# Doubled query and key operands of an attention: copied by VectorE and ScalarE from one load, or stored twice and loaded by the DMA

## The chip, the cores and the metric

The kernel runs on one core of a Trainium2 chip. The metric is the device time of one execution in microseconds (us). One core has the engines TensorE (PE), VectorE (DVE), ScalarE (ACT), GpSimd (POOL) and SyncE (SP); SP does no arithmetic here and issues most of the DMA transfers. The transfers themselves are carried out by the core's 16 DMA engines.

## The reference

Two blocks are computed, each with a residual: a cross-attention with 16 heads of 16 columns, and a transformer block with 16 heads of 64 columns and a mixture of experts behind it. The change touches the queries and keys of both attentions' inner loop, and how those of the second one travel. All is float32; B = 4 batches, S = 512 tokens, D = 256.

```python
x = x + xattn(layernorm(x), ctx, ctx)        # first attention: H=16, Dh=16, causal
x = x + ffn(layernorm(x))                    # holds the second attention
# inside ffn:
xn = rmsnorm(x, gamma1)
q, k, v = (xn @ w + b).reshape(b, s, 16, 64)  # for q, k and v
q, k = rope(q, theta), rope(k, theta)
attn = softmax(where(causal, q @ k.T / 8, -inf));  ctx = attn @ v
attn_out = ctx @ o_w + o_b + xn
an = rmsnorm(attn_out, gamma2)
out = shared_mlp(an) + top3_of_31_experts(an) + an + attn_out
```

## The kernel before

The program is a row of stages with a barrier of all engines between them: `project1` (q, k, v of the first attention), `attention(two=False)`, `project2` (output projection, norms, q, k, v and rotary embedding of the second attention), `attention(two=True)`, `mix`, `route`, `experts`, `combine`. Each stage is written as one in-order program for each engine, and semaphores order the engines against each other. Nothing is planned or scheduled by a compiler: what stands first in an engine's program is issued first, and an engine that waits holds up all that stands behind.

**What the doubled operands are.** TensorE multiplies in a format (fp32r) that keeps fewer bits than float32. The second attention therefore splits each q and k into a high part, rounded to that format, and a low part, the rest. Of one head it needs `qa` = [q high; q low] (128 partitions x 512), `ka` = [k high; k high] (128 x 512), `qm` = [q high; a row for the maximum] (65 rows) and `km` = [k low; ones] (64 rows that change). A score is the sum of two matmuls, `qa` by `ka` (L609, L617) and `qm` by `km` (L610, L619).

**How they come about before.** `project2` works in 32 units; a unit is 4 heads of q or of k. TensorE fills two banks `ub`, VectorE makes four products `prod` (L1158), GpSimd adds them into `rot` (L1087, a ring of four), and SP stores the two halves of the unit to the DRAM tensor `qs2` or `ks2` (L934). A destination of such a store is 4 heads x 32 rows x 512; every row is 2 KB. After each second unit SP stores 512 KB of values `vs2` (L939). (`project1` stores its q and k in the form 8 heads x 16 rows x 512, L162.) In the second attention SP loads 64 rows of q and 64 rows of k of each head into `raw` (L447, L448; a ring of four). ACT copies k high and q high out of it (L723, L724), DVE q high and k high (L782, L783) and subtracts for the two low parts (L785, L787).

**The loop over the 64 heads** is a software pipeline in which step r holds the scores of head r (PE L609, L610), the row maxima of head r (DVE L772), the transposition of the maxima of head r-1 (PE L694, ACT L744), the shifted scores of head r-2 (PE L617, L619), their exponentials (ACT L732) and masks (POOL L575), and the product with the values for head r-6 (PE L626). Of a quad of four heads SP issues first the loads of the four heads, then the stores of an older quad's output `o2` (L477) and sums, then the load of values (L460) and two loads of expert weights `w1` (L469), all on one queue. The maxima go to `mx` and DVE copies them to `mxr` (L803) in both attentions.

Of the kernel before, what the change touches and what calls it, by code (L numbers as in the profile page):

```python
# [8 lines left out]
F32 = mybir.dt.float32  # L9
# [32 lines left out]

KCOL = [0, 512, 1024, 896]
# [306 lines left out]
def attention(nc, c, t, two):  # L350
# [18 lines left out]
    NLOAD = 2 if two else 3  # L369
# [4 lines left out]
    SLOTS = 4 if two else 8  # L374
    OUTS = 2 if two else 1
    with a.stack:
        raw = a.sb("raw", [P, 4, S]) if two else None
# [5 lines left out]
        keep_q = a.sb("keep_q", [P, 1]) if two else None  # L383
# [3 lines left out]
        junk = a.sb("junk", [P, SB, S], BF16)  # L387
        mx = a.sb("mx", [P, 2, SB])
# [4 lines left out]
        ssb = a.sb("ssb", [P, 2, S]) if two else None  # L393
# [11 lines left out]
        rows_set, masked, summed, split_dve, split_act = (a.sem(n) for n in ("rows_set", "masked", "summed", "split_dve", "split_act"))  # L405
        set_up, scored, reduced, maxed, turned, row_set, st_done, exp_done = (a.sem(n) for n in (
            "set_up", "scored", "reduced", "maxed", "turned", "row_set", "st_done", "exp_done"))
# [29 lines left out]
        def _(sp):  # L437
            def load_stacks(it, j):

                for r in range(4 * j, 4 * j + 4):  # L440
                    if two:

                        ge(sp, split_dve, it, 32, 4 * (r - 3))
                        sp.nop(nofuse=True)
                        ge(sp, split_act, it, 16, 2 * (r - 3))
                        sp.nop(nofuse=True)
                        sp.dma_start(raw[0:D2, r % 4, :], stacks_q[8 * it + r]).then_inc(loaded[r], 16)  # L447
                        sp.dma_start(raw[D2:P, r % 4, :], stacks_k[8 * it + r]).then_inc(loaded[r], 16)  # L448
# [24 lines left out]
            def store_quad(it, j):  # L473
# [4 lines left out]
                if two:  # L478
                    ge(sp, s_copied, it, 2, j + 1)
                    sp.dma_start(sums_d[2 * it + j], ssb[0:P:32, j % 2, :]).then_inc(s_stored[j % 2], 16)  # L480
# [24 lines left out]
            def inputs_stored(batches):  # L505

                if two:
                    for i in range(4):
                        sp.wait_ge(c.u_out[i], 32 * 2 * batches)
# [9 lines left out]
            if not two:  # L519
# [13 lines left out]
            if two:  # L533
                for i in range(2):
                    sp.wait_ge(c.resid_out[i], 16 * 2 * B // 2)
# [22 lines left out]
        def _(pool):  # L558

            if two:  # L560
                pool.memset(qm[KR:ROWS, :, :].bitcast(F32), 0.0).then_inc(set_up, 1)
                pool.wait_ge(set_up, 1)
                pool.memset(keep_q[:, :], 0.0).then_inc(set_up, 1)
                pool.memset(ones[:, :], 1.0).then_inc(set_up, 1)
                pool.wait_ge(set_up, 3)
                pool.memset(keep_q[0:D2, :], 1.0).then_inc(set_up, 1)
# [37 lines left out]
        def _(pe):  # L604
# [26 lines left out]
            def step(it, r):  # L631
# [58 lines left out]
                if mid:  # L690
                    ge(pe, maxed, it, 8, r)
# [25 lines left out]
        def _(act):  # L717
            def split(it, r):

                sl = r % SLOTS  # L720
                act.wait_ge(loaded[r % 8], 16 * NLOAD * (it + r // 8 + 1))
                ge(act, st_done, it, 24, 3 * (r - 4) + 3)
                act.activation(ka[0:D2, sl, :], raw[D2:P, r % 4, :], ACT.Copy).then_inc(split_act, 1)  # L723
                act.activation(qm[0:KR + 1, sl, :], raw[0:KR + 1, r % 4, :], ACT.Identity, scale=keep_q[0:KR + 1, 0:1])\  # L724
                   .then_inc(split_act, 1)

            def step(it, r):
# [6 lines left out]
                if two and there(it, r + 1):  # L734
                    split(it, r + 1)
# [16 lines left out]
                if p % (4 // OUTS) == 4 // OUTS - 1 and there(it, p):  # L752
# [4 lines left out]
                    if two and n % 2 == 1:  # L757
                        n = n // 2
                        ge(act, s_stored[n % 2], it, 16, 16 * (n // 2))
                        act.activation(ssb[:, n % 2, :], sums[:, :], ACT.Copy).then_inc(s_copied, 1)  # L760
# [1203 lines left out]
```

## Time and profile before

| | us |
|---|---|
| median of 3 runs | 1365.74 (1361.62 to 1381.8) |
| the profiled execution | 1350.47 |
| its span, first to last instruction | 1348.8 |
| `project2`, its loop over the units | about 343 to 550 |
| second attention | about 550 to 912 |

The profiled execution is 15.3 us below the median. Its span is 1.7 us shorter than its own time.

### The profile page before, as it was taken

To read this page: it belongs to the slowest core of one execution; us is meant where nothing else is said; L and a number is where in the kernel's file an instruction comes from. 1 tells how busy PE (TensorE), PEld (TensorE's weight loads), DVE (VectorE), ACT (ScalarE), POOL (GpSimd) and SP (SyncE) were. 2 spreads that over 40 slices of the span, in tenths; PEclk is the share of its full clock that TensorE was granted. 3 is DMA by queue.
4 is the path that set the end of the run, shared out by engine and by line. 5 is a ranking of instruction groups with operands and counts; after the bars stand their busy time and mean duration, and the time that the engine had idled before them with its cause. 6 is when DMAs were issued, how large, how long until landed. Compare 5 with 4: busy or idle time off the path is not lost. (4 is left out here: it accounts for less than half of the span.)

```text
span 1348.8 us, 23783 instructions
## 1 busy us (share of the span) xinstructions
PE 1040.6 (77%) x5894; PEld 739.8 (55%) x5895; DVE 830.8 (62%) x2258; ACT 564.5 (42%) x1143; POOL 657.1 (49%) x965
## 2 busy tenths in 40 slices
PE   4855899972997986289999999995688458999841
PEld 2424555531775764166656566553566247999720
DVE  7634677768564654499999999960233583444344
ACT  1224788853122020267776777650122203555400
POOL 3002333335562643067776777772642036666476
PEclk8976999985998998589999999997799758999955
DMA  5654744451543444325433434337796303444444
GB/s 155 181 194 135 186 112 114 107 128 38 170 154 138 160 151 145 117 82 135 150 109 128 138 101 144 107 121 203 202 259 204 107 0 110 131 133 131 107 126 121
DMA packets 177277, 183.26 MB, mean 136 GB/s; under 512 B 62914, under 2 KB 127201, under 8 KB 177218
## 3 DMA queue, kind: packets, MB, share of 16 engines
q1 hardware_dynamic: 157010, 150.79, 37.3%
q0 software_dynamic: 6048, 16.52, 5.1%
q10 hardware_dynamic: 14160, 15.26, 3.8%
q8 instruction: 25, 0.41, 0.1%
q14 instruction: 34, 0.28, 0.1%
HBM read 110.98 MB, written 71.40 MB: 135 GB/s over the span
## 5 line engine op out<-in xcount | busy, mean ns | idle before, releaser
L772 DVE CUSTOM_DVE_ANT_0 a_junk<-a_sc,keep_mask_qk 128x512 bf16<-128x512 f32 (+3 forms) x512 | 230.8, 488 | 76.7 <-PE a_sc L610 68.8
L575 POOL TENSOR_SCALAR_AFFINE_SELECT a_probs<-a_probs 128x128 f32<-128x128 f32 (+1 forms) x384 | 164.0, 431 | 216.0 <-ACT a_probs L732 214.5
L732 ACT ACTIVATE a_probs<-a_st 128x512 f32<-128x512 f32 (+1 forms) x384 | 193.8, 523 | 91.9 <-PE a_st L619 88.8
L626 PE MATMUL a_ob<-a_probs,a_vals 128*32 128x512 f32 (+7 forms) x1024 | 146.4, 463 | 3.2 <-POOL a_probs L575 2.4
L1087 POOL TENSOR_TENSOR rope_rot<-p_prod 128x512 f32<-128x512 f32 x64 | 81.2, 1289 | 118.1 <-DVE p_prod L1158 82.9
L609 PE MATMUL a_sc<-a_ka,a_qa 128*128 128x512 f32 (+3 forms) x256 | 88.6, 356 | 60.6 <-DVE a_km L787 29.1
L1705 POOL DMA_INDIRECT ex_xg<-an,ex_idc x78 | 77.9, 998 | 58.7 <-issue 50.3
L1777 DVE COPY ex_w<-keep_w 128x514 f32 x78 | 38.6, 495 | 91.3 <-ACT ex_hid L1761 82.3
L1385 PE MATMUL mx_op<-keep_ow,mx_oT 128*128 128x256 f32 x256 | 67.3, 422 | 35.1 <-POOL mx_oT L1405 33.6
L609 PEld LDWEIGHTS a_sc<-a_ka,a_qa 128*128 128x128 f32 x256 | 50.1, 196 | 72.1 <-issue 30.5
L619 PE MATMUL a_st<-a_qm,a_km 128*128 128x512 f32 (+3 forms) x256 | 86.6, 340 | 0.0
L593 POOL TENSOR_TENSOR a_part<-a_part,a_probs 128x256 f32<-128x256 f32 (+1 forms) x128 | 81.6, 638 | 10.0
L1737 PE MATMUL ex_hb<-ex_xT,ex_w 128*128 128x128 f32 x624 | 84.1, 279 | 0.0
L617 PE MATMUL a_st<-a_qa,a_ka 128*128 128x512 f32 (+3 forms) x256 | 83.4, 326 | 0.4 <-ACT a_qm L744 0.4
L610 PE MATMUL a_sc<-rope_km,rope_qm 128*128 128x512 f32 (+3 forms) x256 | 66.3, 342 | 22.1 <-DMA rope_qm<-rope_zero 21.8
L983 ACT ACTIVATE rope_vout<-p_vb 128x512 f32<-128x512 f32 x32 | 18.8, 598 | 151.3 <-DMA vs<-rope_vout 112.5
L619 PE MATMUL a_st<-rope_qm,rope_km 128*128 128x512 f32 (+3 forms) x256 | 72.3, 355 | 12.0 <-DMA a_vals<-vs 8.6
L1746 PE MATMUL ex_yb<-keep_w,ex_hid 128*128 x312 | 80.6, 381 | 0.0
L1385 PEld LDWEIGHTS mx_op<-keep_ow,mx_oT 128*128 128x128 f32 x256 | 52.8, 211 | 47.2 <-POOL mx_oT L1405 26.0
L610 PE MATMUL a_sc<-a_km,a_qm 128*128 128x512 f32 (+3 forms) x256 | 78.0, 330 | 0.0
L1737 PEld LDWEIGHTS ex_hb<-ex_xT,ex_w 128*128 128x128 f32 x624 | 77.6, 195 | 0.1
L619 PEld LDWEIGHTS a_st<-a_qm,a_km 128*128 128x128 f32 x256 | 49.2, 192 | 48.9 <-issue 43.1
(259 smaller groups left out, 2359.5 us busy)
## 6 DMA issues: line engine op xcount, KB each, us to landing
ks<-rope_rot SPq DMA_DIRECT2D x56, 256.0 KB
qs<-rope_rot SPq DMA_DIRECT2D x56, 256.0 KB
o<-a_osb SPq DMA_DIRECT2D x48, 256.0 KB, 2.6
ye<-ex_y SPq DMA_DIRECT2D x78, 128.0 KB
vs<-rope_vout SPq DMA_DIRECT2D x16, 512.0 KB, 12.3
a_raw<-qs SPq DMA_DIRECT2D x64, 128.0 KB
a_raw<-ks SPq DMA_DIRECT2D x64, 128.0 KB
a_vals<-vs SPq DMA_DIRECT2D x16, 512.0 KB, 4.0
```

The source lines that it names most:

```text
L575: return pool.affine_select(out=cols, in_=cols, compare_op=ALU.is_ge, fill=0.0, base=0, pattern=[[0, cols.shape[1]], [1, P]], channel_mult ...
L593: pool.tensor_tensor(rest, rest, probs[:, h % 8, KCOL[kb]:KCOL[kb] + KLEN[kb]], ALU.add)\
L609: pe.matmul(out, qa[:, sl, q], ka[:, sl, k], start=True, stop=False)
L610: return pe.matmul(out, qm[:, sl, q], km[:, sl, k], start=not two, stop=True)
L617: pe.matmul(out, ka[:, sl, k], qa[:, sl, q], start=True, stop=False)
L619: return pe.matmul(out, km[:, sl, k], qm[:, sl, q], start=not two, stop=True)
L626: mm = pe.matmul(ob[M * hh:M * hh + M, P * kb:S], vals[:, n % 2, kb, hq, :], probs[:, (4 * n + hq) % 8, KCOL[kb]:KCOL[kb] + KLEN[kb]], sta ...
L732: act.activation(probs[:, h % 8, lo:hi], st[:, lo:hi], ACT.Exp).then_inc(exp_done, 1)
L772: return dve.tensor_tensor_reduce(out=junk[:, qb, 0:n], in0=src, in1=c.mask_qk[:, S - n:S], scale=1.0, scalar=-3e38, op0=ALU.add, op1=ALU. ...
L1087: pool.tensor_tensor(rot[:, u % ROT, half, :], prod[:, u % 2, 2 * half, :], prod[:, u % 2, 2 * half + 1, :], op)\
L1385: mm = pe.matmul(op[i // 2][:, D * (i % 2):D * (i % 2) + D], oT[:, g % RING, P * i:P * i + P], ow[:, m, :], start=(m == 0 and i % 2 == 0), ...
L1737: mm = pe.matmul(hb[n % 2][:, P * m:P * m + P], w1[:, n % 2, FF * k + P * m:FF * k + P * m + P], xT[:, n % 2, k, :], start=(k == 0), stop= ...
```

## The change

`project2` now splits q and k itself. ACT copies each half of `rot` into `roth` (the high part), DVE subtracts it from `rot` (the low part), and SP stores both, four stores a unit where there were two. The tensor `qs2` has 129 rows a head (low, high, and a row of zeros written once), `ks2` has 128 (high, low). In the second attention four loads a head bring `qa`, `qm`, `ka` and `km` straight into place; `ka` reads the 64 rows of k high twice, by an access pattern whose first dimension is 2 with a step of nothing. `raw`, its copies on ACT and DVE, and their semaphores are gone, and `qa`, `ka`, `qm`, `km` have eight slots for four. SP waits for the memset of `qm` before the first load. In both attentions the maxima are written to `mxr` directly, and PE's transposition waits for `reduced`. To make room, `prod` lies over `wqkv`, and `x1` and `xn` belong to `project2` alone, which is why SP waits for their stores at its end.

```diff
 load_stacks, second attention:
-                        ge(sp, split_dve, it, 32, 4 * (r - 3))
-                        sp.nop(nofuse=True)
-                        ge(sp, split_act, it, 16, 2 * (r - 3))
-                        sp.nop(nofuse=True)
-                        sp.dma_start(raw[0:D2, r % 4, :], stacks_q[8 * it + r]).then_inc(loaded[r], 16)
-                        sp.dma_start(raw[D2:P, r % 4, :], stacks_k[8 * it + r]).then_inc(loaded[r], 16)
+                        ge(sp, st_done, it, 24, 3 * (r - SLOTS) + 3)
+                        head_q, head_k = stacks_q[8 * it + r], stacks_k[8 * it + r]
+                        sp.dma_start(qa[:, r % SLOTS, :].bitcast(F32), head_q[0:P, :]).then_inc(loaded[r], 16)
+                        sp.dma_start(qm[0:KR + 1, r % SLOTS, :].bitcast(F32), head_q[D2:P + 1, :]).then_inc(loaded[r], 16)
+                        sp.dma_start(ka[:, r % SLOTS, :].bitcast(F32), head_k[0:D2, :].rearrange("(o d) n -> o d n", o=1)
+                                     .to_broadcast([2, D2, S])).then_inc(loaded[r], 16)
+                        sp.dma_start(km[0:D2, r % SLOTS, :].bitcast(F32), head_k[D2:P, :]).then_inc(loaded[r], 16)
...
 PE, step of the attention:
-                        ge(pe, split_dve, it, 32, 4 * r + 4)
-                        ge(pe, split_act, it, 16, 2 * r + 2)
+                        pe.wait_ge(loaded[r], 16 * NLOAD * (it + 1))
...
-                    ge(pe, maxed, it, 8, r)
+                    ge(pe, reduced, it, 24, 3 * (r - 1) + 3)
...
 DVE, step of the attention (the two splits of ACT and DVE are removed):
-                if two and there(it, r + 1):
-                    split(it, r + 1)
...
-                    ge(dve, reduced, it, 24, 3 * r + 3)
-                    ge(dve, turned, it, 8, r - 1)
-                    dve.tensor_copy(mxr[:, r % 2, :], mx[:, r % 2, :]).then_inc(maxed, 1)
...
 project2, SP:
+            def store_unit(u):
+                b, g, is_k = u // UNITS, u % UNITS // 2, u % 2
+                dst = t["ks2" if is_k else "qs2"][b * H + 4 * g:b * H + 4 * g + 4]
+                for done, src, row in ((rot_high, roth, 0 if is_k else D2), (rot_low, rot, D2 if is_k else 0)):
+                    for half in range(2):
+                        sp.wait_ge(done, 2 * u + half + 1)
+                        sp.dma_start(dst[:, row + 32 * half:row + 32 * half + 32, :], src[:, u % ROT, half, :].bitcast(F32))\
+                          .then_inc(u_out[u % ROT], 16)
...
-                    for half in range(2):
-                        sp.wait_ge(rotated, 2 * u + half + 1)
-                        sp.dma_start(dst[:, 32 * half:32 * half + 32, :], rot[:, u % ROT, half, :]).then_inc(u_out[u % ROT], 16)
+                    if u:
+                        store_unit(u - 1)
...
 project2, ACT and DVE, after unit u - 1 has been rotated:
+                    act.wait_ge(rotated, 2 * u + half + 1)
+                    act.activation(roth[:, u % ROT, half, :], rot[:, u % ROT, half, :], ACT.Copy).then_inc(rot_high, 1)
...
+                    dve.wait_ge(rot_high, 2 * u + half + 1)
+                    dve.tensor_sub(rot[:, u % ROT, half, :].bitcast(F32R), rot[:, u % ROT, half, :],
+                                   roth[:, u % ROT, half, :].bitcast(F32)).then_inc(rot_low, 1)
```

What SP issues in the middle of `project2`, before (x2 are the two halves of a unit; `vs` are the values):

```order
L934 DMA qs<-rope_rot 4x32x512 x2
L934 DMA ks<-rope_rot 4x32x512 x2
L939 DMA vs<-rope_vout 128x4x256
L934 DMA qs<-rope_rot 4x32x512 x2
L934 DMA ks<-rope_rot 4x32x512 x2
```

The same place after the change:

```order
L896 DMA ks<-rope_roth 4x32x512 x2
L896 DMA ks<-rope_rot 4x32x512 x2
L896 DMA qs<-rope_roth 4x32x512 x2
L896 DMA qs<-rope_rot 4x32x512 x2
L913 DMA vs<-rope_vout 128x4x256
L896 DMA ks<-rope_roth 4x32x512 x2
L896 DMA ks<-rope_rot 4x32x512 x2
```

Each unit has four stores of the form 4x32x512 in place of two, half of them from `roth`; the values are stored as before.

What SP issues for two heads of the second attention, before:

```order
L447 ISA
L447 DMA a_raw<-qs 64x512
L448 DMA a_raw<-ks 64x512
L418 REGISTER_ALU x2
L447 ISA
L447 DMA a_raw<-qs 64x512
L448 DMA a_raw<-ks 64x512
```

For one head after the change, and the step to the next:

```order
L443 DMA a_qa<-qs 128x512
L444 ISA
L444 DMA a_qm<-qs 65x512
L445 ISA
L445 DMA a_ka<-ks 128x1x512
L447 ISA
L447 DMA a_km<-ks 64x512
L416 REGISTER_ALU
```

Two loads of 64 rows have become four, of 128, 65, 128 and 64 rows; the third is the one that reads 64 rows twice.

What DVE does from one head's last maximum to the next head's second, in the second attention, before:

```order
L803 CAST a_mxr<-a_mx 128x4
L772 ISA a_junk,a_mx<-a_sc,keep_mask_qk 128x512
L772 ISA a_mx 128x1
L782 CAST a_qa<-a_raw 64x512
L783 CAST a_ka<-a_raw 64x512
L785 TENSOR_TENSOR a_qa<-a_raw,a_qa 64x512
L787 TENSOR_TENSOR a_km<-a_raw,a_ka 64x512
L772 ISA a_junk,a_mx<-a_sc,keep_mask_qk 128x256
```

And after:

```order
L754 ISA a_junk,a_mxr<-a_sc,keep_mask_qk 128x512
L754 ISA a_mxr 128x1
L754 ISA a_junk,a_mxr<-a_sc,keep_mask_qk 128x256
L754 ISA a_mxr 128x1
```

The four split operations and the copy of the maxima are gone; the maximum over the 256 columns follows on that over the 512.

## Rows read from the trace of the kernel before

**Rows 1.** Stages: busy us of each engine, granted clock, DMA share, GB/s.

```profile
343.00:550.00 207.00, 172.37 (x674) 126.36 (x672) 113.51 (x215) 34.00 (x80) 96.86 (x82) 0.92 0.42 147
550.00:912.00 362.00, 316.18 (x2021) 209.38 (x2023) 316.66 (x835) 242.40 (x431) 247.44 (x388) 0.95 0.40 121
650.00:850.00 200.00, 184.51 (x1217) 120.36 (x1217) 184.30 (x493) 142.53 (x255) 144.63 (x227) 1.00 0.39 122
```

**Rows 2.** DMA share and GB/s in 40 slices of 343 to 550 (`project2`).

```profile
DMA  5344262522775252525237342332425625252423
GB/s 199 135 136 129 89 173 86 174 96 93 250 237 179 105 178 101 178 101 181 103 128 262 137 176 107 139 141 101 178 101 203 229 100 178 100 178 101 176 103 138
```

**Rows 3.** Three short stretches; same columns as the stages.

```profile
70.00:75.00 5.00, 5.00 (x12) 2.23 (x11) 3.03 (x8) 2.06 (x3) 0.00 (x0) 0.92 0.52 203
540.00:545.00 5.00, 0.00 (x0) 0.00 (x0) 0.00 (x0) 0.00 (x0) 0.00 (x0) 0.50 0.27 102
941.00:945.00 4.00, 0.46 (x3) 0.06 (x1) 0.00 (x0) 0.00 (x0) 0.00 (x0) 0.95 1.09 240
```

**Rows 4.** SP's queue in `project2`: start us, us to issue, line, transfer, count.

```profile
347.47 1.90 SPq L934 DMA_DIRECT2D qs<-rope_rot  x2
352.51 1.77 SPq L934 DMA_DIRECT2D ks<-rope_rot  x2
...
405.91 1.22 SPq L934 DMA_DIRECT2D qs<-rope_rot  x2
...
455.59 3.38 SPq L934 DMA_DIRECT2D qs<-rope_rot  x2
...
504.96 3.25 SPq L934 DMA_DIRECT2D qs<-rope_rot  x2
...
546.29 2.41 SPq L939 DMA_DIRECT2D vs<-rope_vout  x1
```

**Rows 5.** Waits in `project2`: engine, operation, releaser, us in total, times, longest.

```profile
ACT rope_vout L983 <- DMA vs<-rope_vout: 112.5, 12, 15.2
...
POOL rope_rot L1087 <- DMA qs<-rope_rot: 22.3, 4, 9.4
```

**Rows 6.** VectorE in the second attention, 650 to 850: busy us, mean ns.

```profile
L785 DVE TENSOR_TENSOR a_qa<-a_raw,a_qa 64x512 fp32r<-64x512 f32 x37 | 27.5, 744 | 1.2
L787 DVE TENSOR_TENSOR a_km<-a_raw,a_ka 64x512 fp32r<-64x512 f32 x38 | 26.1, 687 | 1.2
...
L783 DVE CAST a_ka<-a_raw 64x512 fp32r<-64x512 f32 x38 | 25.8, 680 | 1.2
L782 DVE CAST a_qa<-a_raw 64x512 fp32r<-64x512 f32 x38 | 24.8, 653 | 0.0
...
L803 DVE CAST a_mxr<-a_mx 128x4 fp32r<-128x4 f32 x38 | 16.0, 420 | 4.3
```

**Rows 7.** TensorE's waits, 650 to 850.

```profile
PE a_sc L609 <- DVE a_mx L772: 13.3, 23, 0.9
PE a_sc L609 <- ACT a_probs L732: 2.2, 5, 0.5
```

**Rows 8.** Start of the second attention, in order of time.

```profile
550.11 1.80 POOL L561 MEMSET a_qm<- 64x2048 f32 x1 [13.62 <-POOLq L59]
550.30 0.91 SPq L447 DMA_DIRECT2D a_raw<-qs  x1
```

**Rows 9.** List of DMA issues: other transfers of the second attention, KB, us to landing.

```profile
o<-a_osb SPq DMA_DIRECT2D x48, 256.0 KB, 2.6
...
a_vals<-vs SPq DMA_DIRECT2D x16, 512.0 KB, 4.0
...
keep_w<-in_L_ffn_re_w SPq DMA_DIRECT2D x24, 256.0 KB, 4.2
```

**Rows 10.** Operations of `project2` like the added ones.

```profile
L983 ACT ACTIVATE rope_vout<-p_vb 128x512 f32<-128x512 f32 x32 | 18.8, 598 | 151.3 <-DMA vs<-rope_vout 112.5 <-PE p_vb L1049 38.8
...
L1148 DVE TENSOR_TENSOR p_xlo<-p_op,p_xh 128x512 fp32r<-128x512 f32 x6 | 3.9, 686 | 4.0 <-ACT p_xh L976 4.0
```

More of the change, by code:

```diff
@@ L41 @@
 SP1 = 3 * D1
+JUNK = [0, P, 3 * P, 6 * P]
 KCOL = [0, 512, 1024, 896]
@@ L368, in attention @@
     PEELED = 2
-    NLOAD = 2 if two else 3
+    NLOAD = 4 if two else 3
     NV = 1 if two else SB
@@ L392, in attention @@
         osb = a.sb("osb", [P, 2, S])
-        ssb = a.sb("ssb", [P, 2, S]) if two else None
+        ssb = a.sb("ssb", [P, S]) if two else None
         sc = [a.ps("sc0"), a.ps("sc1")]
@@ L508, in inputs_stored @@
                     for i in range(4):
-                        sp.wait_ge(c.u_out[i], 32 * 2 * batches)
+                        sp.wait_ge(c.u_out[i], 64 * 2 * batches)
                     for i in range(2):
@@ L517, in inputs_stored @@
                         sp.wait_ge(c.v1_out[n % 4], 32 * (n // 4 + 1))
-            if not two:
+            if two:
+                sp.wait_ge(set_up, 1)
+            else:
                 sp.wait_ge(c.rows1, 4)
@@ L562, in _ @@
                 pool.wait_ge(set_up, 1)
[L563 to L566, printed above, removed]
+                pool.memset(ones[:, :], 1.0).then_inc(set_up, 3)
             else:
@@ L717, in _ @@
         def _(act):
[L718 to L725, printed above, removed]
             def step(it, r):
@@ L758, in step @@
                         n = n // 2
-                        ge(act, s_stored[n % 2], it, 16, 16 * (n // 2))
-                        act.activation(ssb[:, n % 2, :], sums[:, :], ACT.Copy).then_inc(s_copied, 1)
+                        ge(act, s_stored[(n - 1) % 2], it, 16, 16 * ((n - 1) // 2 + 1))
+                        act.activation(ssb[:, :], sums[:, :], ACT.Copy).then_inc(s_copied, 1)
             act.wait_ge(set_up, 4)
-            if two:
-                split(0, 0)
-            steps(act, step, HEADS + 5, PASSES - 1 if two else PASSES)
+            steps(act, step, HEADS + 5, PASSES)
         @block.vector
@@ L808, in _ @@
                 dve.memset(km[KR:KR + 1, :, :].bitcast(F32), 1.0).then_inc(rows_set, 2)
-                split(0, 0)
-            steps(dve, step, HEADS - 1, PASSES - 1 if two else PASSES)
+            steps(dve, step, HEADS - 1, PASSES)
             dve.wait_ge(first_in, 16 if two else 32 * DC)
@@ L869, in project2 @@
         bvp, ones = a.sb("bvp", [33, W2], F32R), a.sb("ones", [33, P], F32R)
-        prod = a.sb("prod", [P, 2, 4, S])
+        prod = c.wqkv[:, 0:2, :, :].rearrange("p i k (m n) -> p i (k m) n", n=S)
         ROT = 4
-        rot = c.rot
+        rot, roth = c.rot, c.roth
         vout = c.vout[:, :].rearrange("p (n d) -> p n d", n=2)
@@ L942, in _ @@
                     store(b + 1)
+            store_unit(UNITS * B - 1)
+            sp.wait_ge(z_out, 16)
+            for i in range(2):
+                sp.wait_ge(r_st[i], 16 * 2 * B // 2)
         @block.scalar
@@ L1096, in _ @@
             pool.memset(bvp[:, :].bitcast(F32), 0.0).then_inc(bias_set, 1)
+            pool.wait_ge(bias_set, 2)
+            pool.memset(zeros[:, :], 0.0).then_inc(bias_set, 1)
             aside(0, 1)
+            pool.wait_ge(bias_set, 5)
             for i in range(3):
```

71 lines of the change are left out of this document (34 added, 37 removed).

## The prediction

> **What bounds the kernel now.** I read the stages first, then the DMA share inside them, then the queue that feeds the DMA engines, and last the waits. The change touches two stages: the loop of `project2` (207 us) and the second attention (362 us) [rows 1].
>
> In `project2` no compute engine is full over the stage: PE is busy 172.4 of 207 us, DVE 113.5, ACT 34.0, POOL 96.9 [rows 1]. The DMA share looks harmless too, 0.42. But the slices of that share [rows 2] never fall below 0.2, and again and again they rest at 2, with 100 to 101 GB/s. The clean case is 540 to 545 us, where nothing computes and only the stores of the last units are draining: share 0.27 of 16 engines, 102 GB/s [rows 3]. 0.27 x 16 is 4.3: four engines work, twelve stand still, 25.5 GB/s for each of the four. These stores have 4 heads as their outermost dimension in DRAM. The stores of `project1`, with 8 heads outermost, run at share 0.52 and 203 GB/s: eight engines, 25.4 GB/s each [rows 3]. A stretch in which transfers with 64 and 128 rows outermost flow has share 1.09, all sixteen [rows 3]. So **the outermost count on the DRAM side sets how many DMA engines a transfer uses**, and `project2` is bound by four of them. The rest agrees: SP reaches the first store of batches 1, 2 and 3 at 405.9, 455.6 and 505.0 us, 49.5 us a batch of 8 units [rows 4]; two stores of 256 KB at 102 GB/s take 2 x 2.57 = 5.14 us a unit, 41 of the 49.5. ACT waits 112.5 us for the stores of values that stand in the same queue, and POOL for its ring [rows 5].
>
> The second attention is another matter. In 650 to 850 us PE is busy 184.5 and DVE 184.3 of 200 us [rows 1]; 38 heads pass (38 maxima copies [rows 6]), 5.26 us each. DVE is full: PE's idle time there is 13.3 us of waiting for DVE's maxima and 2.2 for ACT [rows 7], 0.41 us a head. The DMA share is 0.39.
>
> **What the change removes.** Four split operations on DVE, (27.5 + 26.1 + 25.8 + 24.8)/38 = 2.74 us a head, the copy of the maxima, 0.42 [rows 6], and two copies on ACT. DVE stops being a bound, and PE's 0.41 us a head is the most that this can return: 64 x 0.41 = 26 us. What is late next is then PE itself at 4.85 us a head, if the operands come. In the first attention only the 4-column copy goes, and I count nothing for it; PE is the full engine there as well.
>
> **What it adds in `project2`.** For each of 32 units, ACT copies two halves (0.60 us each) and DVE subtracts two (0.69) [rows 10]: 38 us on ACT and 44 on DVE in the stage. Both are hidden: DVE would have 158 of at least 207 us. If a unit were no longer paced by the stores they would still fit beside PE. What isn't hidden is the transfer. Two more stores a unit, of the same form 4x32x512 from the same queue, are 5.14 us more on the same four engines, and no slice of the stage has room on them [rows 2]. 32 x 5.14 = 164 us. Batch 0 had some slack, as its stores began at 347.5 and batch 1's at 405.9, 58.4 us for a batch that costs 49.5 [rows 4]; I take off 8.9, and put on 1.3 for the split ahead of the first store. **Term 1: +157 us.** Ends: 120 (more slack in batch 0, and values stored beside) and 175.
>
> **What it adds in the second attention.** Per head, on the busiest DMA engine: the load of `ka` is 256 KB of writes from an access pattern of 2 x 64 x 512. By the rule of counts just read it runs on two engines, 131 KB each; at 25.5 GB/s that is 5.14 us. No row shows a count of 2, nor a small outermost dimension that doesn't step, so this is an extrapolation from 4 and 8. `qa` (128 rows on 16 engines) adds 8 rows of 2 KB, 0.64 us; `qm` with 65 rows can't be dealt out evenly on 16, 5 rows, 0.40; `km` 4 rows, 0.32. Together 6.50 us a head, 26.0 a quad. On the same engines lie, per quad, a sixteenth of 512 KB of values, of two outputs of 256 KB and of two weight loads of 256 KB [rows 9], 96 KB, 3.9 us. When all sixteen run they give less each (240 GB/s, 15 each, in the worst stretch [rows 3]); for that I add 1 us. 30.9 us a quad, 7.7 a head, against PE's 4.85: **the two DMA engines become the bound**. 16 quads are 494 us. The stage before has 362 - 64 x 5.26 = 25 us of lead-in and tail; that stays, and the wait for the memset of `qm`, twice as long (2 x 1.80 us, ahead of the first load [rows 8]), adds 2. 521 against 362. **Term 2: +159 us.** Its lower end is the case in which `ka` is spread over all sixteen: 26 us gained, 2 lost, -24. Its upper end takes 15 GB/s for `ka` alone, 8.7 us, +225 on top; it is nearer to 25.5, as fourteen engines are idle while it runs.
>
> Eight slots don't help, since they buy lead and not rate. The stores of `o2` and the values stand behind loads in the same queue, so ACT (L756) and PE wait in bursts for them, once a quad; but after such a wait two heads' loads are still queued, some 13 us, and PE frees the next slot in 5. So the two engines never run dry. PE will stand still for about a third of the stage. Its clock is then a second worry: it is granted 0.50 of full speed in the drained stretch and 1.00 in the dense one [rows 1, 3]. At half speed 4.85 us would be nearly 9, more than 7.7; a few us of each quad at that level fit into its 12 us of slack, all of it would not.
>
> The DMA page of the Trainium skill ("DMA: Bandwidth & Descriptors", section "Why a DMA increments its semaphore by 16 and not by 1") says that a transfer runs on the largest number up to 16 that divides the slowest dimension other than 1 of both access patterns. The same page's rules for kernel authors warn that a leading zero-stride broadcast of c copies confines the transfer to at most c engines. The rows on 4 and 8 agree; for `ka` no row of this case shows it. By it term 2 stays at +159, and by a plain reading of the stage's mean DMA share of 0.39 as free room it would be -24.
>
> **The sum.** 1350.5 (the profiled execution) + 157 + 159 = 1666.5. The median of the runs lies 15.3 above that execution, so I expect 1682 as a median; forecast 1680.
>
> **Rivals.**
> - *`ka` is spread wide.* The step-less dimension might not count as outermost. Then each head costs an engine 16 KB for `ka`, a quad's loads and the rest fit into PE's 19.4 us, and the attention ends PE-bound. For it: the loads of this kernel have not shown a 2. Against: every store with 4 or 8 outermost kept to that number. Time: 1350.5 + 157 - 24 + 15 = 1499.
> - *The two engines run slower, or PE's clock stays at half.* At 9 us a head for want of clock, the stage takes 576 + 27 = 603: 1682 + 82 = 1764; with `ka` at 15 GB/s over 1800.
> - *The added stores are free as well (the other side).* This is one mechanism: the stores are dealt over more than four engines once `roth` and the 129-row tensor replace `rot` and the 64-row one. It decides at 204 GB/s, where four stores take the time that two take now. Together with a wide `ka` it gives 1350.5 - 24 + 15 = 1342, 1.7% below the median. Against it: the form stays 4x32x512, and the drained stretch held at 102 GB/s with nobody in its way.
> - *The operands are not loaded as said.* The instructions listed show that they are; no chance of its own.
>
> **How the numbers follow.** The forecast's case (both narrow) has 0.80, `ka` wide 0.12, over 1800 us 0.05, stores free 0.03. The forecast's own spread comes from term 1 at its lower end (-37), 60 GB/s rather than 51 for `ka` (-45), and a clock-bound attention (+82) with the upper end of term 1 (+18): 1600 to 1785, widened to 1800. That leaves out the wide `ka`, the free stores and the tail, 0.20. A measurement of this kernel tells about 2% from no change. Faster by more has 0.01, within 2% 0.02, slower 0.97.
>
> **What would show it.** In `project2`: slices at share 0.25 to 0.27 and 101 GB/s for most of the stage, batches 90 us apart, and PE under half busy. In the second attention: slices at share 0.13 and 51 GB/s between peaks, a mean of 7.7 us from head to head, PE waiting for the load of `ka` or `km` and no longer for DVE, DVE busy some 2 us a head. The prediction is wrong if the attention's idle slices stay near 0 and heads pass in under 5 us (`ka` is wide), if batches of `project2` stay under 60 us, or if `mix` and the later stages, where I change nothing, move.

## The result, and the profile of the changed kernel

The changed kernel takes **1708.96 us** (median of 10 runs, 1706.99 to 1717.59), the kernel before 1358.35 us (10 runs, 1346.81 to 1381.8). The ratio is 1.262, with a 95% interval of 1.258 to 1.267: 26% slower. Some executions of a kernel fall in a state that is about 2% slower; medians here are over all executions, ratios over the others alone, so a ratio is not quite the quotient of its medians. The profiled execution took 1708.11 us, its span is 1705.6 us; before they were 1350.5 and 1348.8.

I cut the span into stages at events of SP's queue. `project2` begins with the first load of `rope_rT` from `r` and ends with the first load of the second attention. That attention ends with the first load of `mx_oT` by the next stage. Three rows of the changed kernel's tile views give its marks (after the counts and durations in ns, start of the first and of the last):

```profile
L881 SPq DMA_DIRECT2D rope_rT<-r x6: 574/620/1121, 332.5 to 430.1; - x6
...
L443 SPq DMA_DIRECT2D a_qa<-qs x64: 359/434/5552, 713.5 to 1223.4; - x64
...
L1243 SPq DMA_DIRECT2D mx_oT<-o x32: 333/361/605, 1282.3 to 1380.6; - x32
```

| us | `project2` | second attention | all the rest | span |
|---|---|---|---|---|
| before | 216.3 | 368.5 | 764.0 | 1348.8 |
| changed | 381.0 | 568.8 | 755.8 | 1705.6 |
| difference | +164.7 | +200.3 | -8.2 | +356.8 |

The whole loss lies in the two stages that the change touches. Of the rest, the part behind the second attention is 423.3 us long against 430.0; the other kernels below have 427.3 to 435.1 there with no change in it, so I read nothing from these us. The stage view of the changed kernel, which answers to [rows 1], shows no compute engine near full (columns: PE, PEld, DVE, ACT, POOL busy, granted clock, DMA share, GB/s):

```profile
343.00:713.00 370.00, 190.31 (x669) 135.85 (x668) 168.31 (x280) 71.29 (x144) 103.06 (x83) 0.75 0.35 129
713.00:1282.00 569.00, 348.05 (x2048) 230.80 (x2048) 128.28 (x515) 161.95 (x305) 199.78 (x386) 0.78 0.43 136
```

In `project2` TensorE's busy share fell from 0.83 to 0.51 and VectorE's from 0.55 to 0.45; ScalarE's alone rose, from 0.16 to 0.19. In the attention all fell. The mean DMA share shows no full resource either: 0.35 and 0.43. One has to look at the slices.

**`project2`.** The DMA line of 500 to 520 us, in 40 slices of half a microsecond:

```profile
DMA  2222222222222222222222222222222222223998
GB/s 106 102 98 98 100 98 98 102 102 98 104 98 107 102 102 98 107 102 102 98 107 98 107 98 102 102 107 98 102 102 102 102 98 107 102 102 137 381 360 279
```

It rests at 2 with 98 to 107 GB/s (unrounded, over 500 to 518 us: share 0.26, 102 GB/s), four engines, as in the dips of [rows 2] and the drained stretch of [rows 3]. The dips have become the rule. SP's queue gives the pace. Once a batch it stores `x`; three of these stores that follow each other start at:

```profile
420.00 2.44 SPq L887 DMA_DIRECT2D x<-p_x  x1
...
517.89 2.51 SPq L887 DMA_DIRECT2D x<-p_x  x1
...
607.78 0.94 SPq L887 DMA_DIRECT2D x<-p_x  x1
```

97.9 and 89.9 us a batch, where [rows 4] show 49.5. In the wait view of this stage GpSimd waits for the stores of its ring, ScalarE for the store of values in the same queue, and TensorE for ScalarE:

```profile
POOL rope_rot L1075 <- DMA ks<-rope_rot: 126.1, 13, 18.7
...
ACT rope_vout L961 <- DMA vs<-rope_vout: 104.1, 13, 8.5
...
PE p_vb L1034 <- ACT rope_vout L961: 66.9, 7, 21.8
```

**The second attention.** One quad, from the stores of one to those of the next (931.6 to 964.7 us), in 40 slices of 0.83 us:

```profile
DMA  2982589899931116871111119841111188511111
GB/s 84 394 327 82 113 290 290 231 314 201 327 92 50 48 47 173 219 277 45 52 49 52 52 59 245 285 134 49 49 52 49 52 215 272 183 45 49 52 49 52
```

Two levels follow each other: runs of 1 at 45 to 59 GB/s, most of them at 49 to 52, and bursts above them. A 1.5 us window inside such a run gives the unrounded value, share 0.13, which is 2.1 of 16 engines:

```profile
961.00:962.50 1.50, 1.50 (x10) 1.36 (x9) 1.18 (x6) 0.81 (x2) 0.36 (x3) 1.00 0.13 49
```

SP's queue shows the pace of the quads and of the heads within one:

```profile
931.61 1.12 SPq L476 DMA_DIRECT2D o<-a_osb  x2
939.51 0.60 SPq L445 DMA_DIRECT2D a_ka<-ks  x1
944.85 0.59 SPq L445 DMA_DIRECT2D a_ka<-ks  x1
951.97 0.58 SPq L445 DMA_DIRECT2D a_ka<-ks  x1
958.67 0.66 SPq L445 DMA_DIRECT2D a_ka<-ks  x1
964.88 0.99 SPq L476 DMA_DIRECT2D o<-a_osb  x2
...
997.78 1.10 SPq L476 DMA_DIRECT2D o<-a_osb  x2
```

33.3 and 32.9 us a quad, and within one 5.3 to 7.1 us from head to head. At the start of the stage, where there is no output to store yet, TensorE waits for the loads themselves. `km` is the last load of a head and stands behind `ka` in the queue:

```profile
732.79 0.80 PE L605 MATMUL a_sc<-a_ka,a_qa 128*128 128x512 f32 x1 [2.92 <-DMA a_km<-ks]
...
739.65 0.79 PE L605 MATMUL a_sc<-a_ka,a_qa 128*128 128x512 f32 x1 [2.98 <-DMA a_km<-ks]
```

The first seven heads pass like this, 6.7 to 7.3 us each, with 1.7 to 3.8 us of such waiting from the second on. The waits of 760 to 1250 us answer to [rows 7]:

```profile
DVE a_junk L754 <- PE a_sc L606: 368.2, 74, 22.7
...
ACT a_osb L740 <- DMA o<-a_osb: 173.7, 13, 18.8
PE a_ob L622 <- ACT a_osb L740: 169.1, 13, 18.5
```

DVE now waits for PE and no longer the other way round, as the change intends. But PE stands for ScalarE's copy of the output, and ScalarE for the store of the output before. That store lies in the queue behind loads: its landing took 10.2 to 10.4 us in this quad against 2.6 in [rows 9]. This is the loads' lack of rate seen from its far end; in 760 to 1250 us a single row has TensorE wait for a load of q or k, `km` with 4.6 us. Who reads only the top row of the waits would blame the stores of `o`, which the change doesn't touch. The experiments settle which it is.

### The profile page after: what moved, and what is told of

Its sections match the earlier page's. It is cut to its first block and busy times, and to the rows that moved or that the text cites. A ratio compares the mean times of both kernels' runs of the same rounds, so it can differ in the third digit from the quotient of the medians.

```text
span 1705.6 us, 23397 instructions
## 1 busy us (share of the span) xinstructions
PE 1084.6 (64%) x5894; PEld 767.0 (45%) x5895; DVE 673.8 (40%) x1938; ACT 520.1 (30%) x1079; POOL 614.5 (36%) x964
## 5 line engine op out<-in xcount | busy, mean ns | idle before, releaser
L571 POOL TENSOR_SCALAR_AFFINE_SELECT a_probs<-a_probs 128x128 f32<-128x128 f32 (+1 forms) x384 | 125.1, 330 | 466.4 <-ACT a_probs L718 466.1
L622 PE MATMUL a_ob<-a_probs,a_vals 128*32 128x512 f32 (+7 forms) x1024 | 162.1, 493 | 187.7 <-ACT a_osb L740 169.9
L1075 POOL TENSOR_TENSOR rope_rot<-rope_wqkv 128x512 f32<-128x512 f32 x64 | 82.6, 1309 | 250.2 <-DMA ks<-rope_rot 126.1
L605 PE MATMUL a_sc<-a_ka,a_qa 128*128 128x512 f32 (+3 forms) x256 | 95.7, 382 | 90.7 <-DMA a_km<-ks 89.3
L622 PEld LDWEIGHTS a_ob<-a_probs,a_vals 128*32 128x32 f32 (+1 forms) x1024 | 39.7, 130 | 212.7 <-ACT a_osb L740 154.2
L1156 DVE TENSOR_TENSOR rope_rot<-rope_rot,rope_roth 128x512 fp32r<-128x512 f32 x64 | 57.4, 918 | 125.1 <-ACT rope_roth L968 123.7
L605 PEld LDWEIGHTS a_sc<-a_ka,a_qa 128*128 128x128 f32 x256 | 57.0, 223 | 95.3 <-issue 73.7
L740 ACT ACTIVATE a_osb<-a_ob 128x512 f32<-128x512 f32 x48 | 28.5, 595 | 185.7 <-DMA o<-a_osb 180.1
L606 PE MATMUL a_sc<-a_km,a_qm 128*128 128x512 f32 (+3 forms) x256 | 84.6, 356 | 0.0
L606 PE MATMUL a_sc<-rope_km,rope_qm 128*128 128x512 f32 (+3 forms) x256 | 64.2, 335 | 25.9 <-DMA rope_qm<-rope_zero 25.5
L968 ACT ACTIVATE rope_roth<-rope_rot 128x512 fp32r<-128x512 f32 x64 | 39.5, 628 | 131.4 <-POOL rope_rot L1075 131.1
## 6 DMA issues: line engine op xcount, KB each, us to landing
o<-a_osb SPq DMA_DIRECT2D x48, 256.0 KB, 10.2
```

The source lines that it names most:

```text
L571: return pool.affine_select(out=cols, in_=cols, compare_op=ALU.is_ge, fill=0.0, base=0, pattern=[[0, cols.shape[1]], [1, P]], channel_mult ...
L605: pe.matmul(out, qa[:, sl, q], ka[:, sl, k], start=True, stop=False)
L606: return pe.matmul(out, qm[:, sl, q], km[:, sl, k], start=not two, stop=True)
L622: mm = pe.matmul(ob[M * hh:M * hh + M, P * kb:S], vals[:, n % 2, kb, hq, :], probs[:, (4 * n + hq) % 8, KCOL[kb]:KCOL[kb] + KLEN[kb]], sta ...
L1075: pool.tensor_tensor(rot[:, u % ROT, half, :], prod[:, u % 2, 2 * half, :], prod[:, u % 2, 2 * half + 1, :], op)\
```

## Experiments

The theory is that of the prediction: a transfer runs on as many DMA engines as its outermost count in DRAM, the added stores on 4 and the load of `ka` on 2, and the two stages are bound by that. The rivals: the stages are bound by bytes (the added stores and loads are simply too many), by the zero step of `ka`'s access pattern (the same rows are read twice), or by the stores of `o`. Expectations are quoted as they were put down before each run. Where I speak of a stage's length, it is from the same marks as above.

**e1: `ka` in two loads.** The same bytes to the same places, but 64 rows are outermost in each load.

```diff
-  sp.dma_start(ka[:, r % SLOTS, :].bitcast(F32), head_k[0:D2, :].rearrange("(o d) n -> o d n", o=1)
-               .to_broadcast([2, D2, S])).then_inc(loaded[r], 16)
+  for half in range(2):
+      sp.dma_start(ka[D2 * half:D2 * half + D2, r % SLOTS, :].bitcast(F32), head_k[0:D2, :]).then_inc(loaded[r], 16)
```

> The changed kernel, but k high reaches ka by two plain loads of 64 rows each, with 64 as outermost count, in place of one load whose outermost count is 2. The bytes moved are the same. Theory (the outermost count sets how many DMA engines a transfer uses): no load is held to two engines, the second attention falls from 569 us to about 345 (PE-bound, 4.85 us a head and 35 of lead-in and tail), the whole to about 1485 us. Rival (it is the amount of bytes, or HBM being read twice, that costs): the whole stays within 15 us of 1709.

Measured: 1493.07 us (4 runs), ratio 1.096 [1.084, 1.109]. The second attention fell from 568.8 to 341.6 us, `project2` stayed (386.5). The DMA line of 850 to 1000 us has no run of 1 left:

```profile
DMA  8898999789996789999999999999999999999887
```

All 200 us that the stage had lost, and 27 more, hung on how one load was written down. Bytes are ruled out, since e1 moves as many; so are the stores of `o`, which stand where they stood: ScalarE's wait for them is 8.5 us in e1's 760 to 1050 us, where it was 173.7 in 760 to 1250.

**e2: two real heads outermost in place of the zero step.** The load takes the first 64 rows of two neighbouring heads, so the count is 2 and both steps are real.

```diff
-  sp.dma_start(ka[...], head_k[0:D2, :].rearrange("(o d) n -> o d n", o=1).to_broadcast([2, D2, S]))
+  sp.dma_start(ka[...], stacks_k[bass.ds(8 * it + r - r % 2, 2), 0:D2, :])
```

> The changed kernel, but ka is loaded from the k high rows of two different heads, so the outermost count stays 2 and no row is read twice in one load (the lower half of ka then holds another head's rows, so the scores are not the reference's). Theory (the count of 2 is the cause): unchanged, 1700 to 1720 us. Rival (the step of nothing is the cause, a repeated source is slow): it falls towards 1485.

Measured: 1715.69 us (4 runs), ratio 1.260 [1.248, 1.272]; the second attention takes 568.7 us, as the changed kernel to 0.1 us. The zero step costs nothing by itself. What e1 took away besides is the count of 2.

**e9: four outermost.** The same with 4 heads of 32 rows.

```diff
-  sp.dma_start(ka[...], head_k[0:D2, :].rearrange("(o d) n -> o d n", o=1).to_broadcast([2, D2, S]))
+  sp.dma_start(ka[...], stacks_k[bass.ds(8 * it + r - r % 4, 4), 0:D2 // 2, :])
```

> The changed kernel, but ka is loaded from 32 rows of each of four heads, so its outermost count is 4 (the scores are not the reference's). Bytes and rows are the same. Theory (engines used = the count, 25.5 GB/s each): ka takes 2.57 us a head in place of 5.14, a quad 33.1 - 10.3 = 22.8 us, still over PE's 19.4; the second attention takes 569 - 165 = 404 us, the whole about 1545. Rival (a count is either narrow or wide, with no scale between): it ends at 1709 or at 1493.

Measured: 1566.27 us (4 runs), ratio 1.161 [1.155, 1.168]; the second attention takes 419.5 us. Counts of 2, 4 and 64 give 568.7, 419.5 and 341.6 us: a scale, not a switch. I had expected 404 and 1545; the 15 us more in the stage I read as the lower rate of bursts on all engines, as for term 2 below; no run isolates it.

**e3: the stores of q and k with 32 rows outermost.** The host lays the weights out so that a stacked unit's rows come with the heads inside, and the store is written rows first. Four stores a unit and their bytes stay.

```diff
-  x[n] = np.moveaxis(w, 4, 2).reshape(x[n].shape)
+  x[n] = w.transpose(0, 1, 4, 3, 2).reshape(x[n].shape)
...
-  sp.dma_start(dst[:, row + 32 * half:row + 32 * half + 32, :], ...)
+  sp.dma_start(dst[:, row + 32 * half:row + 32 * half + 32, :].rearrange("h d n -> d h n"), ...)
```

> The changed kernel, but the columns of the q and k weights, their biases and theta are dealt so that a unit's partitions run row by row and head by head inside a row; the stores of rot and roth then have 32 rows outermost in place of 4 heads. Bytes, rows and the number of stores are the same. Theory: the stores use sixteen engines, project2 is bound by PE again (172 us busy before) and takes 175 to 200 us in place of 370; the second attention stays at 569; the whole comes to 1520 to 1545 us. Rival (the added copies on ACT and DVE and the longer chain hold project2 back): over 1600.

Measured: 1556.83 us (4 runs), ratio 1.142 [1.129, 1.155]. `project2` fell from 381.0 to 223.0 us, so the narrow stores were the cause there too. But I had expected 175 to 200 us for the stage and 1520 to 1545 for the kernel. Something else holds it at 223.

**e4: both** (e3's stores, e1's loads).

> The edits of the two-loads and of the wide-stores kernel together. Theory: both terms go, 1709 - 224 - 180 = about 1305 us, faster than the kernel before (about 1358) by some 4%. Rival (the two stages share a limit, such as all the bytes on sixteen engines): the gains don't add up and it stays above 1358.

Measured: 1317.92 us (4 runs), ratio 0.967 [0.957, 0.976]; `project2` 222.4 us, second attention 338.8. That is 13 us over what I expected: `project2` gave back 159 us and not 180. With its transfers wide, the changed kernel is faster than the one before. Part of that gain belongs to the stores of the kernel before as well, so the next run asks how much.

**e5: the kernel before with wide stores.** Only the layout of the weights and the stores of q and k are changed (with the load of `theta` that goes with that layout, as in e3), nothing is doubled.

> The kernel before, with only the order of the q and k columns changed so that the stores of rot have 32 rows outermost. Theory (project2 before was bound by four DMA engines, as the prediction read it): the stage gets shorter than its 207 us, by as much as PE's 172 us of work leaves, 15 to 35 us, so 1323 to 1343 us beside 1358. Rival (in the two wide-stores kernels project2 still took 208 us because something other than the added split work and the stores holds it): no change. The difference between this stage and those also prices the added work on ACT and DVE.

Measured: 1305.82 us (5 runs), ratio 0.969 [0.965, 0.973]; `project2` 180.2 us, second attention 362.4. That is more than I expected: `project2` is 36 us shorter than before, and the attention 6, for which I have no cause. So the whole gain of e4 can be had without the change: the loads of the doubled operands save 24 us in the attention (362.4 to 338.8), and their making and storing cost 42 in `project2` (180.2 to 222.4). The wait view of that window names no DMA. The stage views of e5 and e4 in 400 to 500 us:

```profile
400.00:500.00 100.00, 100.00 (x408) 73.67 (x407) 71.49 (x137) 22.51 (x52) 55.62 (x46) 1.00 0.50 179
```

```profile
400.00:500.00 100.00, 86.55 (x323) 61.52 (x324) 88.31 (x145) 35.73 (x76) 53.12 (x41) 0.92 0.62 225
```

In e5 TensorE is full, at full clock. In e4 it isn't, and DVE is busy 88 of 100 us. DVE's rows of e4 in that window, and GpSimd's:

```profile
L1156 DVE TENSOR_TENSOR rope_rot<-rope_rot,rope_roth 128x512 fp32r<-128x512 f32 x30 | 36.0, 1239 | 4.4 <-ACT rope_roth L968 4.4
L1149 DVE SCALAR_TENSOR_TENSOR rope_wqkv<-p_ub,rope_bqk,rope_cos 128x512 f32<-128x512 f32 x15 | 11.1, 741 | 0.1
```

```profile
L1075 POOL TENSOR_TENSOR rope_rot<-rope_wqkv 128x512 f32<-128x512 f32 x30 | 43.8, 1479 | 46.7 <-DVE rope_wqkv L1149 46.7
```

The added subtraction takes 1239 ns, not the 686 of the row that I priced it by [rows 10], and GpSimd's rotation 1479 instead of 1294 in the same window of e5. The order of time shows when (start, duration, count):

```profile
430.94 1.29 DVE L1156 TENSOR_TENSOR rope_rot<-rope_rot,rope_roth 128x512 fp32r<-128x512 f32 x2 [2.21 <-ACT rope_roth L968]
...
436.80 2.96 POOL L1075 TENSOR_TENSOR rope_rot<-rope_wqkv 128x512 f32<-128x512 f32 x2 [6.70 <-DVE rope_wqkv L1149]
437.23 0.74 DVE L1149 SCALAR_TENSOR_TENSOR rope_wqkv<-p_ub,rope_bqk,rope_cos_q 128x512 f32<-128x512 f32 x1
...
437.89 2.42 DVE L1156 TENSOR_TENSOR rope_rot<-rope_rot,rope_roth 128x512 fp32r<-128x512 f32 x2
```

Alone, two subtractions take 1.29 us together, 0.65 each; beside GpSimd's 2.42, 1.21 each. The operation with a PSUM operand doesn't change: L1149 takes 0.74 us beside GpSimd at 437.23, and 0.74 at 435.25, before GpSimd begins. The Trainium skill ("GPSIMD Engine Reference", section "1. Specifications") says that GpSimd's SBUF interfaces are shared with VectorE and that it contends with DVE instructions that have two SBUF inputs. The subtraction has two, of L1149's large operands one comes from PSUM, and the rows agree.

**e8: half of the subtraction given to GpSimd** (on e4). If DVE's row is what holds `project2`, less work on it must shorten the stage.

```diff
+  def rotated_low(u):                                  # on GpSimd, a unit later
+      pool.wait_ge(rot_high, 2 * u + 2)
+      pool.tensor_tensor(rot[:, u % ROT, 1, :].bitcast(F32R), rot[:, u % ROT, 1, :], roth[...], ALU.subtract)
...
-  for half in range(2):                                # on VectorE
+  for half in range(1):
```

> The kernel with both transfers wide, and one of the two low halves of each unit subtracted by GpSimd in place of VectorE. In the kernel with both wide VectorE was busy 181 of 207 us in project2 and its subtraction took 1.24 us beside a running GpSimd, 0.69 without. Theory (VectorE paces that stage): project2 falls from 207 to 190 to 200 us, the whole to 1300 to 1312 us beside 1318. Rival (the two engines slow each other whoever subtracts): no change or slower.

Measured: 1306.9 us (6 runs), ratio 0.970 [0.966, 0.975]; `project2` 210.2 us, 12 less than e4. The stage stays above the 190 to 200 us that I expected. DVE's row was the hold, in part: it has half of the subtractions left, and these take 804 ns on the mean of 400 to 500 us, not 1239. The stage is still 30 us above e5's. For the whole kernel no gain over e4 is shown; the ratios, 0.970 and 0.967, overlap.

**e6: the copy of the maxima alone.** Of the change, only one step is applied to the kernel before: the maxima are written in the form that TensorE reads, and VectorE's copy (0.42 us a head) goes. The waits around it move too: TensorE's transposition waits for the maxima themselves, and VectorE waits for an earlier transposition ahead of its maximum of 512.

```diff
-  op0=ALU.add, op1=ALU.max, accum_out=mx[:, r % 2, qb:qb + 1])
+  op0=ALU.add, op1=ALU.max, accum_out=mxr[:, r % 2, qb:qb + 1])
...
-  dve.tensor_copy(mxr[:, r % 2, :], mx[:, r % 2, :]).then_inc(maxed, 1)
```

> The kernel before, with only the maxima written to mxr directly in both attentions and the copy of four columns left out. The prediction counted nothing for it. Theory: the second attention is bound by DVE, 5.26 us a head, of which the copy is 0.42 us of DVE's time, so it gains up to 64 x 0.4 = 26 us there, and nothing in the first: 1332 to 1358. Rival (PE is as full as DVE, and the 0.41 us that it waits a head have other causes): within 5 us of 1358.

Measured: 1357.6 us (12 runs), ratio 0.999 [0.995, 1.003]; the second attention 366.5 us, 2 less than before. I had called DVE full there, and 0.42 us off a full engine should have shown. Two things took it up. One is that DVE's other operations became longer: its busy time in 650 to 850 us fell from 184.3 to 180.7 us only, not by the copy's 16.0. Three of the four splits, against 653, 680 and 744 ns in [rows 6]:

```profile
L784 DVE TENSOR_TENSOR a_qa<-a_raw,a_qa 64x512 fp32r<-64x512 f32 x38 | 30.4, 799 | 1.2
L782 DVE CAST a_ka<-a_raw 64x512 fp32r<-64x512 f32 x38 | 29.6, 779 | 1.2
L781 DVE CAST a_qa<-a_raw 64x512 fp32r<-64x512 f32 x39 | 28.2, 722 | 0.0
```

That is 0.22 us a head; no run isolates why. The other is waiting, in e6's waits of the same window:

```profile
PE a_sc L608 <- DVE a_mxr L771: 14.1, 28, 0.8
DVE a_junk L771 <- PE a_sc L609: 13.3, 38, 0.7
```

PE waits for DVE as long as in [rows 7], and DVE now waits 13.3 us for PE, once a head (4.2 us, ten times, in the kernel before): each waits for the other. That is a ring, and the order of time shows it:

```profile
706.15 0.50 PE L608 MATMUL a_sc<-a_ka,a_qa 128*128 128x512 f32 x1 [0.19 <-DVE a_mxr L771]
706.48 0.39 PE L609 MATMUL a_sc<-a_km,a_qm 128*128 128x512 f32 x1
...
707.02 0.69 DVE L771 CUSTOM_DVE_ANT_0 a_junk<-a_sc,keep_mask_qk 128x512 bf16<-128x512 f32 x1 [0.24 <-PE a_sc L609]
...
708.32 0.84 DVE L782 CAST a_ka<-a_raw 64x512 fp32r<-64x512 f32 x1
709.19 0.83 DVE L784 TENSOR_TENSOR a_qa<-a_raw,a_qa 64x512 fp32r<-64x512 f32 x1
...
710.05 0.69 DVE L786 TENSOR_TENSOR a_km<-a_raw,a_ka 64x512 fp32r<-64x512 f32 x1
...
710.77 0.42 DVE L771 CUSTOM_DVE_ANT_0 a_junk<-a_sc,keep_mask_qk 128x256 bf16<-128x256 f32 x1
...
711.26 0.50 PE L608 MATMUL a_sc<-a_ka,a_qa 128*128 128x512 f32 x1 [0.45 <-DVE a_mxr L771]
```

The scores of 512 columns wait for the maximum of 256, which frees their PSUM bank. That maximum stands on DVE behind the four splits of the next head, these behind the maximum of 512, and that waits for the scores of 512 columns. Once around takes 711.26 - 706.15 = 5.11 us, with these longer splits in it. The copy of the maxima stood outside the ring; the four splits are in it. It doesn't hold every head: TensorE waits in 28 of 38, and about one of four begins without it (at 653.88 and 674.85 us, for two). In the kernel before, DVE waited for PE only a third as much, so its own row was a little the longer of the two; with the copy gone the ring is what is left. That is my reading of the rows, and e10 is its test.

**e10: one split given to ScalarE.** The theory of the ring predicts what a step inside it is worth, where e6 took one outside. On the kernel before, with wide stores:

```diff
-  dve.tensor_copy(qa[0:D2, sl, :], q).then_inc(split_dve, 1)
+  act.activation(qa[0:D2, sl, :], raw[0:D2, r % 4, :], ACT.Copy).then_inc(split_act, 1)
...
   dve.tensor_sub(km[0:D2, sl, :], k, ...)              # now ahead of the subtraction of q
+  ge(dve, split_act, it, 24, 3 * r + 1)
   dve.tensor_sub(qa[D2:P, sl, :], q, ...)
```

> The kernel before, with the wide stores of e5, and in the second attention one of VectorE's four operations on a head's q and k given to ScalarE: the cast of q to its high part (0.65 us on VectorE). VectorE now does the cast of k, the subtraction of k and then the subtraction of q, which waits for ScalarE's cast. Theory: the second attention before is bound by a ring that goes from the first scores of a head through the maximum of 512, the four VectorE operations and the maximum of 256 to the first scores of the next head, so an operation off VectorE shortens each of the 64 heads by up to 0.65 us, until TensorE's own 4.85 us a head is what is left: the second attention takes 336 to 348 us instead of 362, the kernel 1280 to 1292 us. Rival: the ring is closed elsewhere (TensorE's own row, or ScalarE, which has the exponentials of the head before in its queue and brings the cast late): the second attention stays within 5 us of 362 or becomes longer, the kernel 1300 us or more.

Measured: **1293.34 us** (6 runs), ratio 0.960 [0.956, 0.964], the fastest kernel of this study. Its second attention takes 348.6 us against 362.4 in e5. The direction is the theory's; the kernel lands 1 us beyond its range, the stage at its edge. 0.65 us of DVE work left the ring and 13.7/64 = 0.21 us a head came out. TensorE's own 4.85 us a head allows no more than 0.41; it is busy 192.6 of 200 us in 600 to 800 and waits 7.2 for DVE. e10's rows of that window say where the rest is:

```profile
L785 DVE TENSOR_TENSOR a_km<-a_raw,a_ka 64x512 fp32r<-64x512 f32 x40 | 42.0, 1049 | 1.4
L787 DVE TENSOR_TENSOR a_qa<-a_raw,a_qa 64x512 fp32r<-64x512 f32 x39 | 31.5, 808 | 1.2
```

The subtraction of k was 687 ns [rows 6] and takes 1049 now, that of q 744 and 808: 0.43 us of the 0.65 came back. The order of time puts it beside GpSimd's adds of two SBUF operands:

```profile
652.47 1.67 POOL L593 TENSOR_TENSOR a_part<-a_part,a_probs 128x256 f32<-128x256 f32 x2
...
652.71 1.10 DVE L785 TENSOR_TENSOR a_km<-a_raw,a_ka 64x512 fp32r<-64x512 f32 x1
```

That it is the same contention as in `project2` is read from the overlap; no run takes it apart for this stage.

| kernel | us | ratio to before [95%] | `project2` | second attention |
|---|---|---|---|---|
| changed | 1708.96 | 1.262 [1.258, 1.267] | 381.0 | 568.8 |
| e2 two real heads | 1715.69 | 1.260 [1.248, 1.272] | 381.6 | 568.7 |
| e9 four outermost | 1566.27 | 1.161 [1.155, 1.168] | 380.1 | 419.5 |
| e1 `ka` wide | 1493.07 | 1.096 [1.084, 1.109] | 386.5 | 341.6 |
| e3 stores wide | 1556.83 | 1.142 [1.129, 1.155] | 223.0 | 565.8 |
| e4 both wide | 1317.92 | 0.967 [0.957, 0.976] | 222.4 | 338.8 |
| e8 e4, GpSimd subtracts | 1306.9 | 0.970 [0.966, 0.975] | 210.2 | 336.3 |
| e6 before, no maxima copy | 1357.6 | 0.999 [0.995, 1.003] | 213.7 | 366.5 |
| e5 before, stores wide | 1305.82 | 0.969 [0.965, 0.973] | 180.2 | 362.4 |
| e10 e5, q's cast on ScalarE | 1293.34 | 0.960 [0.956, 0.964] | 180.1 | 348.6 |

Each ratio is to the kernel before as run beside it; the stages are of one profiled execution each. Where two kernels have the same stage, these differ by little: `project2` is 380.1 to 386.5 us in the changed kernel, e1, e2 and e9, and 180.2 and 180.1 in e5 and e10. e4, e5 and e8 can't be told from one another. e10's interval lies just below e5's; the two were not run side by side.

## Why the prediction was right, and where it was off

The forecast was 1680 us, in a range of 1600 to 1800; the median is 1709. The mechanism was the predicted one in both stages. That the number came so near is in part luck. The two stages together lost 49 us more than was said (8 and 41). The rest of the kernel was 8 shorter, and the median lies 0.9 us above the profiled execution where 15.3 were added for that; these two took 23 of it back.

- **The outermost count sets the engines: right.** The count of 4 held for the added stores; the count of 2, which no row of the kernel before showed, came out at share 0.13 and 49 GB/s. The rule that the prediction quoted from the Trainium skill's page "DMA: Bandwidth & Descriptors" (section "Why a DMA increments its semaphore by 16 and not by 1") agrees with all runs here. The warning of a leading zero-stride broadcast (same page, section "Rules for kernel authors") holds by the count alone: e2 has the count without the zero step and is as slow.
- **Term 1, +157: measured +165.** Batches of 89.9 and 97.9 us where 90 was said. From the last store of values of batch 0 to that of batch 3 the stage grew by 123 us (155.9 to 278.6), the 3 x 41 of the sum. The 8 us more lie at the two ends: the slack that I took off for batch 0 was too generous. e3 shows the cause, -158 us with wide stores.
- **Term 2, +159: measured +200; this is the step that was mis-sized.** Two parts. A quad takes 33.1 us, not 30.9. The loads with 64, 65 and 128 rows were priced by their share at 25.5 GB/s an engine, 1.36 us a head; but the two fullest slices of each of the three later bursts show 215 to 285 GB/s, 13 to 18 for each of sixteen engines (e1 gives 249 over 150 us), and such a burst of 514 KB takes, by my estimate from these, some 2.1 us. I had seen that lower rate in [rows 3] and allowed 1 us a quad for it, where by this estimate 4 x 0.74 = 3 us were due. That is 16 x 2.2 = 35 us. Lead-in and tail take 568.8 - 16 x 33.1 = 39 us instead of 27, 12 more. That makes 47; 6 of them fall away since the stage before, cut at the same marks, is 368.5 us and not the 362 of [rows 1].
- **"Nearer to 25.5 for `ka` alone": right.** The low slices show 49 to 52 GB/s on two engines.
- **"The two engines never run dry": right in effect.** The quad of 931.6 to 964.7 us has no slice at 0.
- **PE waits for the loads of `ka` or `km`, it said: right for the first seven heads, wrong in form after them.** From 760 us on the profile's wait view names the store of `o` (173.7 us on ScalarE, 169.1 on PE). The prediction knew of bursts of waiting once a quad, but took them for a side effect; they are where nearly all of the waiting shows. e1 leaves those stores alone and the waiting goes. A head takes 8.3 us on the mean, not 7.7.
- **DVE and ACT work hidden in `project2`: right for the changed kernel, wrong as it was put.** "If a unit were no longer paced by the stores they would still fit beside PE" fell with e3 and e4. Once the stores are wide the work and its stores cost 42 us. The subtraction was priced by a row without GpSimd beside it: 0.69 against 1.24 us in e4's window, 64 x 0.55 = 35 us more on DVE if that held for the stage. In the changed kernel itself it takes 0.92.
- **At most 26 us back from DVE: right to a few us.** e1's and e4's attentions are 27 and 30 us shorter than before, e4's 24 shorter than e5's. In e1 PE is then full (150 of 150 us, below).
- **The maxima copy: counted as nothing for the first attention, and as part of DVE's relief for the second.** e6 shows it is worth nothing in the second either. "DVE is full" was too coarse: right behind DVE's own row stood a ring through DVE of nearly the same length, and half of the freed time went into longer splits.
- **The clock.** It was granted 0.78 on the mean over the stage against 0.95 in [rows 1]. The rows don't show it as the bound: TensorE stood waiting for ScalarE's copy in 169 of 490 us, and in the low run of 961.0 to 962.5 us it is busy throughout with 1.00 granted. e1, with the same PE work, is busy without a gap and has 1.00 in 850 to 1000 us.
- **The rivals.** `ka` wide was put at 1499; e1, which makes it wide, took 1493. "The added stores are free" fell with the +165 us of `project2`, and bytes as the cause with e1 and e3.

What stays open: the remaining 30 us between e8's and e5's `project2`. In 100 us of e8's stage (400 to 500) ScalarE has 39 us of work, GpSimd 76, VectorE 78 and TensorE 92, none full; whether it is the longer way of each unit through four engines or the contention, no run says. Open too is why the splits became longer in e6, and so how much of e6's null is the ring and how much is that.

## What to carry to other kernels

Look at each transfer's outermost count before its bytes: the same 256 KB took two engines or sixteen by the way the pattern was written, and the mean DMA share (0.35 and 0.43 here) hides it; look for slices that rest at a quarter or an eighth. When work moves off a busy engine, ask whether it lies in the ring that sets the pace and what its neighbours will then take (e6: 0.42 us a head for nothing; e10: 0.65 us for 0.21), and when it moves to another, price it by a row that has the same neighbours running. And test the old kernel with the cure that the new one needed: here wide stores alone gave 3.1%, and the change on top of them added nothing that can be told.

## What the runs showed of the hardware that I had not expected

- A transfer's rate is graded by its outermost count: for the 256 KB load, counts of 2, 4 and 64 made the attention 568.7, 419.5 and 341.6 us long. A zero step counts like a real one.
- VectorE's subtraction of two SBUF operands, 128x512 in fp32, takes 0.65 us alone and 1.21 beside GpSimd's operation on SBUF operands, which itself goes from 1.29 to 1.48 us. VectorE's product with one of its large operands in PSUM stays at 0.74.
- With `ka` wide the second attention keeps the DMA engines at share 0.96 and 249 GB/s through 150 us, and TensorE is still full at full clock:

```profile
850.00:1000.00 150.00, 150.00 (x1020) 100.93 (x1018) 59.74 (x253) 79.02 (x150) 98.76 (x191) 1.00 0.96 249
```
